# The last attention of a graph network: weights as products of stored factors, TensorE does all the adding

## What was changed

`prepare` now stores rows of 288 words: the features of each head with a 1.0 behind them, exp(s - m), exp(0.2(s - m)) and the score s itself, where m is a bound on all scores, from the norms of the score columns. An edge's weight is the larger of two products of a factor of the row and a factor of the receiving node. There is no running maximum and no rescaling. The product of row and weight covers the 1.0, so that the sum of the weights comes with it; TensorE adds all eight slots of every octet into one PSUM accumulation per tile. Weights, the factors of the tile and the normalised total are kept in PSUM. If the range of the scores needs it, the whole pass is repeated with other factors for a next band of 56 in the exponent, and a row keeps the first band whose sum suffices. The order in `prepare` is changed too: the first products come ahead of the second transposes, for every caller that normalises.

```diff
@@ prepare
+                def longest():
+                    dve.wait_ge(norm_in, 1)
+                    ch(dve.tensor_reduce(edge[:, 3:4], ps[:, 7, 0:H], AX, ALU.max))
+                    dve.sem_inc(bounded, 1)
+                def edges():
...
+                    ch(dve.tensor_scalar(bands_f[:, :], edge[:, 3:4], 2.0 / powers.SPAN, 1.0, ALU.mult, ALU.add))
...
                         dve.wait_ge(evacuated if copied_rows else multiplied, t + 1)
+                        if powers is not None:
+                            ch.add(dve.tensor_copy(out_rows[:, t, PW:PW + H], ps[:, 3 + j, width:width + H]))
...
+                    if i == 0 and norm:
+                        products(0)
+                        transposes(1)
+                        continue
...
+                def raises(i):
+                    if i == 0:
+                        act.wait_ge(edges_in, 1)
+                    act.wait_ge(taken, (i + 1) * U)
+                    act.activation(turn_rows(i, VW, VW + H), turn_rows(i, PW, PW + H), ACT.Exp, bias=edge[:, 0:1])
+                    act.activation(turn_rows(i, VW + H, PW), turn_rows(i, PW, PW + H), ACT.Exp, bias=edge[:, 1:2], scale=SLOPE).then_inc(raised, 1)
...
+                    act.activation(edge[:, 3:4], edge[:, 3:4], ACT.Sqrt, scale=1.004 * D).then_inc(edged, 1)
...
+                    if powers is not None:
+                        pool.wait_ge(raised, t // U + 1)
@@ attend_heads_beside_experts
-        p = ps[:, 7, 0:(SLOTS + 1) * H].rearrange("p (s h) -> p s h", h=H)
+        q = ps[:, 7, 0:2 * SLOTS * H].rearrange("p (s w) -> p s w", w=2 * H)
+        p = ps[:, 7, 2 * SLOTS * H:3 * SLOTS * H].rearrange("p (s h) -> p s h", h=H)
+        flat = ps[:, 7, 3 * SLOTS * H:3 * SLOTS * H + D]
+        mine = ps[:, 7, 3 * SLOTS * H + D:3 * SLOTS * H + D + 2 * H]
...
+        totals = lambda t: ps[:, bass.ds(5 + t % 2, 1), 0:VW].rearrange("p o n -> p (o n)")
@@ ScalarE: weights() and older_totals() go; per band
+                    act.activation(factors[:, :, :], factors[:, :, :], ACT.Exp).then_inc(raised, 1)
@@ TensorE
-                    for k in range(ADDED):
-                        ins = pe.matmul(totals(o), c.ident[:, :], rows_now[:, k, :, :].rearrange("p h d -> p (h d)"),
-                                        start=(k == 0), stop=opening and k == ADDED - 1)
-                    if not opening:
-                        when(pe, c, scaled, o)
-                        ins = pe.matmul(totals(o), c.ident[:, :], rows_now[:, SLOTS, :, :].rearrange("p h d -> p (h d)"),
-                                        start=False, stop=True)
+                    rows_now = weighed_rows(o + t)
+                    for k in range(SLOTS):
+                        ins = pe.matmul(totals(t), c.ident[:, :], rows_now[:, k, :, :].rearrange("p h d -> p (h d)"),
+                                        start=opening and k == 0, stop=closing and k == SLOTS - 1, skip_group_check=True)
                     ins.then_inc(summed, 1)
@@ VectorE
+                def weights_of(t, o, row):
                     when(dve, c, arrived, o + 1)
...
+                    ch(dve.tensor_tensor(q[:, :, :], buffer(o)[:, :, VW:PW], mine.unsqueeze(1).broadcast_to([P, SLOTS, 2 * H]), ALU.mult))
+                    ch(dve.tensor_reduce(p[:, :, :], q.rearrange("p s (a h) -> p s h a", a=2), AX, ALU.max))
                     if row is not None:
+                        ch(dve.tensor_tensor(p[:, :, :], p[:, :, :], mask_of(masks, row, H), ALU.mult))
+                def values_of(t, o, shared=False):
+                    rows_now = weighed_rows(o + t)
                     when(dve, c, summed, o + t + 1)
-                    ch.add(dve.tensor_copy(rows_now[:, 0:SLOTS, :, DH], weight))
-                    ch.add(dve.tensor_tensor(rows_now[:, 0:SLOTS, :, 0:DH], buffer(o)[:, :, 0:D].rearrange("p s (h d) -> p s h d", h=H),
-                                             weight.unsqueeze(3).broadcast_to([P, SLOTS, H, DH]), ALU.mult))
+                    ch(dve.tensor_tensor(rows_now, buffer(o)[:, :, 0:VW].rearrange("p s (h d) -> p s h d", h=H),
+                                         p[:, :, :].unsqueeze(3).broadcast_to([P, SLOTS, H, DH + 1]), ALU.mult))
                     if not shared:
                         dve.sem_inc(freed, 1)
-                    ch(dve.tensor_tensor(rows_now[:, 0:SLOTS - ADDED, :, :], rows_now[:, 0:SLOTS - ADDED, :, :], rows_now[:, ADDED:SLOTS, :, :], ALU.add))
                     dve.sem_inc(valued, 1)
@@ every engine: the pass over the tiles stands in a loop
+                with dve.Fori(0, bands) as b:
...
+                    tiles(dve, tile, step)
```

More of the change, by code:

```diff
@@ L1 @@
 from contextlib import ExitStack, contextmanager
+import math
 import concourse.bass as bass
@@ L891, in prepare @@
         ps = c.psum
+        if powers is not None:
+            edge = powers.edge
+            squares, bands_f, nobody = sb("squares", [P, KT, H]), sb("bands_f", [P, 1]), sb("nobody", [1, row_width])
+            squared, norm_in, bounded, edged, edges_in = (sem(n) for n in ("squared", "norm_in", "bounded", "edged", "edges_in"))
+            raised, blank, blank_in = (sem(n) for n in ("raised", "blank", "blank_in"))
+            turn_rows = lambda i, lo, hi: out_rows[:, i * U:(i + 1) * U, lo:hi]
         def xn_of(i, j):
@@ L938, in _ @@
                         ahead.load(sp)
+                if powers is not None:
+                    sp.wait_ge(blank, 1)
+                    sp.dma_start(rows[c.N:c.N + 1, :], nobody[:, :]).then_inc(blank_in, 16)
+                    sp.wait_ge(blank_in, 16)
                 if own is not None and place is None:
@@ L992, in weigh @@
                                                      prod[:, :].rearrange("p (h d) -> p h d", h=H), AX, ALU.add))
+                    if powers is not None:
+                        ch(dve.tensor_tensor(squares[:, :, :], w[:, :, width:width + H], w[:, :, width:width + H], ALU.mult))
+                        dve.sem_inc(squared, 1)
                     if transposed:
@@ L1031, in _ @@
                     ch.add(dve.memset(kept_rows[:, :].rearrange("p (t w) -> p t w", w=row_width)[:, :, row_width - 1:row_width], 1.0))
+                if powers is not None:
+                    ch(dve.memset(nobody[:, :], 0.0))
+                    dve.sem_inc(blank, 1)
                 if norm:
                     normalise(0)
+                if powers is not None:
+                    ch.add(dve.memset(out_rows[:, :, 0:VW].rearrange("p t (h d) -> p t h d", h=H)[:, :, :, DH:DH + 1], 1.0))
                 weigh()
@@ L1036, in _ @@
                     normalise(1)
+                if powers is not None:
+                    longest()
+                if vector_reads and norm:
+                    if powers is not None:
+                        edges()
+                    take(0)
                 for i in range(NB):
@@ L1039, in _ @@
                         normalise(i + 2)
-                    if vector_reads:
+                    if vector_reads and (i or not norm):
                         take(i)
@@ L1081, in products @@
                             free(i, j)
+                            if powers is not None and i == 0 and j == U - 1:
+                                pe.wait_ge(bounded, 1)
                             for k in range(KT):
@@ L1087, in _ @@
                 transposes(0)
+                if powers is not None:
+                    pe.wait_ge(squared, 1)
+                    for k in range(KT):
+                        ins = pe.matmul(ps[:, 7, 0:H], c.ones[:, :], squares[:, k, :], start=(k == 0), stop=(k == KT - 1))
+                    ins.then_inc(norm_in, 1)
                 if transposed:
@@ L1137, in _ @@
                 roots(1)
+                if powers is not None:
+                    act.wait_ge(bounded, 1)
+                    act.activation(edge[:, 3:4], edge[:, 3:4], ACT.Sqrt, scale=1.004 * D).then_inc(edged, 1)
                 for i in range(NB):
+                    if i == 0 and norm:
+                        products_out(0)
+                        if powers is not None:
+                            raises(0)
+                        roots(2)
+                        copies(1)
+                        continue
                     if i + 2 < NB:
@@ L1143, in _ @@
                     products_out(i)
+                    if powers is not None:
+                        raises(i)
             @block.gpsimd
@@ L1150, in _ @@
                 last_place = pool.to_reg(c.NT * P - 1)
+                if powers is not None:
+                    pool.wait_ge(blank_in, 16)
                 for t in range(c.NT):
@@ L2260, in closing_row, with attend_heads_beside_experts @@
     return SLOTS + ends % SLOTS + (ends // SLOTS - o + 65535) // 65536 * SLOTS
-def attend_heads_beside_experts(nc, c, name, table, base_row, rows, H, bias, tiny, router, w_in, b_in, w_out, b_out, out):
```

(159 more changed lines are left out.)

156 lines of the change are left out of this document (75 added, 81 removed).

## The computation

```python
def _L3_gnn_ref(x, edge_index, W, att_src, att_dst, bias):   # x: layer-normalised rows
    h = x @ W                                  # [N, heads, 32]
    a_src, a_dst = (h * att_src).sum(-1), (h * att_dst).sum(-1)
    e = leaky_relu(a_src[src] + a_dst[dst], 0.2)
    ex = exp(e - segment_max(e, dst)[dst])
    alpha = ex / (segment_sum(ex, dst)[dst] + 1e-16)
    out = segment_sum(h[src] * alpha, dst) + bias
    return relu(out)
...
x = x + _L3_gnn_ref(_layernorm(x), ...)
x = x + _L3_ffn_ref(_layernorm(x), ...)        # 8 experts of 256 hidden columns, best 2 of 8
```

## Baseline

| what | value |
|---|---|
| time, median of 3 (range) | 5001.35 us (5001.05 to 5002.32) |
| span of the profiled execution | 5004.7 us |
| first and last start of the gathers | 3600.9 and 4871.6 us |
| busy over the span: PE, DVE, ACT, POOL | 63%, 61%, 36%, 39% |
| 4000 to 4200 us: PE, DVE, ACT, POOL busy of 200 us | 130.48, 130.61, 81.95, 147.70 us |
| granted TensorE clock from 4000 to 4200 us | 0.82 |
| granted TensorE clock from 3600 to 3700 us | 0.59 |

### Its profile

One profiled execution on the slowest core, in us unless ns is written; L12 is line 12 of the kernel. 1 busy time (PEld: TensorE's weight loads), 2 busy tenths in 40 slices (PEclk: granted clock), 3 DMA queues, 4 the chain that ended last, 5 costly groups with the idle time before them and its releaser, 6 DMA issues. The chain is left out here.

```text
span 5004.7 us, 72580 instructions
## 1 busy us (share of the span) xinstructions
PE 3154.4 (63%) x16499; PEld 2329.9 (47%) x16500; DVE 3072.0 (61%) x7378; ACT 1801.8 (36%) x3688; POOL 1953.4 (39%) x1879
## 2 busy tenths in 40 slices
PE   0531065698798695377844799768244566666667
PEld 0431055586686584355632344456223344444445
DVE  8887687687688656244537754542456666666663
ACT  0143043476575121144421544322123443433332
POOL 1136400200200251677732000036377776766651
PEclk9999999899898697588977899889667788888889
DMA  1412244552552323211225454422443333333340
GB/s 33 78 20 45 19 169 197 182 158 83 192 157 82 115 65 107 93 37 37 42 58 201 148 174 159 155 82 66 142 99 98 98 95 84 92 85 86 80 73 22
DMA packets 316390, 501.29 MB, mean 100 GB/s; under 512 B 142854, under 2 KB 230989, under 8 KB 314152
## 3 DMA queue, kind: packets, MB, share of 16 engines
q1 hardware_dynamic: 188710, 259.82, 16.5%
q0 software_dynamic: 83376, 189.53, 14.8%
q10 hardware_dynamic: 44114, 50.05, 2.9%
HBM read 366.97 MB, written 137.50 MB: 101 GB/s over the span
## 5 line engine op out<-in xcount | busy, mean ns | idle before, releaser
L2399 POOL DMA_INDIRECT l3a_got<-rows,l3a_idx x832 | 909.3, 1093 | 372.1 <-issue 251.6
L2488 PE MATMUL ps<-l3a_v,ident 128*128 x1016 | 381.4, 539 | 514.6 <-DVEq L2631 513.0
L1660 PE MATMUL ps<-l0a_all_rows,l0a_w 128*128 128x257 f32 x2500 | 558.4, 384 | 40.8 <-DVE l0a_w L1769 39.7
L2488 PEld LDWEIGHTS ps<-l3a_v,ident 128*128 128x128 f32 x1016 | 257.6, 265 | 620.6 <-issue 565.4
L1660 PEld LDWEIGHTS ps<-l0a_all_rows,l0a_w 128*128 128x128 f32 x2500 | 472.9, 191 | 127.0 <-issue 57.4
L2070 PE MATMUL ps<-l2a_table,l2a_count 128*128 128x512 bf16 x1875 | 409.3, 381 | 38.2 <-ACT l2a_count L1995 38.2
L2861 POOL DMA_INDIRECT l1a_got<-rows,l1a_idx x336 | 335.6, 999 | 117.4 <-issue 117.4
L2434 ACT ACTIVATE l3a_v<-ps,l3a_older x816 | 186.1, 290 | 408.3 <-PE ps L2493 347.2
L2070 PEld LDWEIGHTS ps<-l2a_table,l2a_count 128*128 128x128 bf16 x1875 | 184.0, 98 | 263.8 <-issue 46.1
L2624 DVE TENSOR_TENSOR l3a_v<-l3a_got,ps 128x2048 f32 x127 | 290.5, 2287 | 1.1 <-issue 1.1
L2884 PE MATMUL ps<-xt,l1w_w 128*128 x640 | 194.6, 460 | 119.4 <-ACT l1a_h L2939 74.4
(11 more groups left out here) (1017 smaller groups left out, 6643.3 us busy)
## 6 DMA issues: line engine op xcount, KB each, us to landing
l0a_held<-counts SPq DMA_DIRECT2D x130, 640.0 KB
counts<-count_held SPq DMA_DIRECT2D x13, 3200.0 KB
l2a_held<-counts SPq DMA_DIRECT2D x65, 640.0 KB, 3.8
l3a_got<-rows,l3a_idx POOLq DMA_INDIRECT x832
l_y<-l1a_y_sb ACTq DMA_DIRECT2D x20, 640.0 KB, 3.2
l2a_table<-rows SPq DMA_DIRECT2D x16, 640.0 KB, 5.2
l2a_state<-l1a_fresh ACTq DMA_DIRECT2D x1, 9984.0 KB
l2a_seen<-l2a_state POOLq DMA_DIRECT2D x12, 768.0 KB, 6.0
```

The source lines that it names most:

```text
L1660: ins = pe.matmul(sums_of(n, k, D + 1), w[:, at, k * P:(k + 1) * P], all_rows[:, at, 1:RW], start=(at == 0), stop=(at == HI - 1))
L2399: pool.indirect_dma_start(out=got[:, at:at + RW], out_offset=None, in_=rows[:, :], in_offset=bass.IndirectOffsetOnAxis(ap=idx[:, a, k:k + ...
L2488: ins = pe.matmul(totals(o), c.ident[:, :], rows_now[:, k, :, :].rearrange("p h d -> p (h d)"), start=(k == 0), stop=opening and k == ADDE ...
```

## Timing with the edit

Run time went down by 3.3%.

| | before | after |
|---|---|---|
| time, median of 4 runs | 5001.84 us | 4837.49 us |
| range | 5001.05 to 5005.33 us | 4835.03 to 4840.63 us |
| span of the profiled execution | 5004.7 us | 4833.5 us |
| first and last start of the gathers | 3600.9 and 4871.6 us | 3604.4 and 4705.3 us |

The ratio is 0.9667 (95% interval 0.9655 to 0.9678): 3.3% faster, at 4,837 us inside the predicted range of 4,815 to 4,945 us.

What follows compares the result with a forecast made beforehand. GpSimd's gathers were taken to bound the last attention, with a floor of 1,082 us, 199 us under today; 199 - 45 (waits) - 15 (preparation) = about 139 us less, so 4,862 us, likely between 4,815 and 4,945 us.

Steps and rivals of the forecast that it cites:

- the gathers' floor: Last attention: 832 gathers at 1.30 us each (1.00 us plus 0.30 us issue) need 1,082 us, 199 us under today.
- the addition holds gathers up: Last attention: a gather meeting VectorE's 1.26 us addition of two SBUF operands takes 1.97 us, undisturbed 1.00 us.
- both delays: Last attention: gathers lengthened by VectorE's addition, and GpSimd's 120.4 us of waits for buffers VectorE frees; both shrink.
- the 160 us of the addition: VectorE in the last attention: keeps its large product and has slack, the addition alone being 127 x 1.26 = 160 us.
- TensorE's work: Last attention: eight slots added an octet, 2032 half-products; 1,000 us or a little more, just inside the gathers' floor.
- the waits left over: Last attention: some 45 us of waits remain beside the gathers' floor.
- Preparation: Gains exponentials, a bound and copies, and its order changes: about 15 us more.
- The tail: The experts' tail after the last gather: 130 us, stays.
- The strongest way to slower: Last attention: TensorE stays at 539 ns, 1,526 us of work, 185 us beyond today, 5,185 us; slower by over 0.2%: 0.11.
- The one pass over the tiles: Last attention: largest source score near 7 by the inputs' scales against a band of 56, so one pass.

## Afterwards

### Why the prediction was right, and which of its terms were off

**The main cause of the 164 us.** The last attention goes at the pace at which GpSimd issues 832 gathers, and the change removes two things that held these up. VectorE's addition of two operands in SBUF made the gathers that met it longer: 78.7 us of busy time is gone. And ScalarE rescaled TensorE's running total for every octet; the exponentials of the next octet stood behind that in ScalarE's program, VectorE waited for them, and buffers came free late: GpSimd's waits for buffers fell from 120.4 to 23.4 us. The measured pace after is 830.6 us of gathers and 247.9 us of issue, 1078.5 us, and 31.4 us of waits. How the 97.0 us of waits divide between the rescaling and the running maximum with its exponentials is shown only where TensorE did all the adding: there the rescaling was 135.7 us, and 40.8 us were left.

| gathers' busy us | their waits for freed buffers, us | time, us | kernel |
|---|---|---|---|
| 909.3 | 120.4 | 5,001.84 | before: addition and rescaling |
| 834.4 | 199.9 | 5,013.54 | before, addition moved to TensorE, rescaling kept |
| 835.7 | 115.0 | 4,922.43 | the same, half of TensorE's additions left out (half of the edges are missing from the sums) |
| 835.0 | 64.2 | 4,873.26 | addition moved to TensorE, rescaling left out (earlier octets are missing from the sums) |
| 903.6 | 29.0 | 4,917.55 | after, addition back on VectorE |
| 1031.2 | none | 5,009.35 | after, the octet's weights in SBUF |
| 830.6 | 23.4 | 4,837.49 | after |

**Right: the bound and the gathers' floor.** The prediction took the stage to be paced by gathers of 1.00 us with 0.30 us of issue, and put the floor at 832 x 1.30 = 1,082 us; 1,078.5 was measured. With half of TensorE's additions left out, the kernel after gets only 15 us faster (4,822.24 us), so that it is not TensorE that paces.

**Right: the addition holds gathers up.** Put back into the kernel after, it costs 80 us, 73.0 of them in the gathers themselves. That the cause is the place of the operands, not VectorE's load, is shown by the run in which only the octet's weights were moved from PSUM to SBUF: the large product took 2.36 us instead of 2.35, the gathers grew by 200.6 us, and the time was 5,009.35 us. The weights stood in PSUM before the change already, so that the large product is no part of the gain; it would have become a loss. The Trainium skill (SBUF — State Buffer, "Who interferes with whom") states that a VectorE instruction with two SBUF inputs contends with a GpSimd instruction that reads SBUF, as the second input comes through a shared read interface. By that rule a gather, which reads its indices from SBUF, waits; these traces agree, with 1.89 us beside an addition and 2.84 us beside the product against 1.00 us. The same section of the Trainium skill tells of a tensor_tensor that did not stall DMA; for the gathers here the measurement decides, and they are held up.

**Right as a whole, not part by part.** The prediction said that deleting the addition, the rescaling and the running maximum together would shrink both delays, and named the 160 us of the addition as slack that VectorE wins. The parts do not add up one by one. The addition moved to TensorE alone gained nothing (5,013.54 us, against 5,004.07 us for the kernel before measured beside it): the 74.9 us that the gathers won came back as 79.5 us of waits, though VectorE was spared the addition. TensorE's four further additions lengthen the loop with the rescaling, and VectorE waited 218.0 us for ScalarE's exponentials instead of 88.5 us. Without the rescaling that wait is 45.8 us, TensorE can do all the adding, and buffers are freed in time. The other way round, with the addition left on VectorE and the rescaling and the maximum gone, the gain is 86.5 us. So it was not VectorE's slack that freed the buffers. The prediction did not name the loop, and that its sum came out although it did not price it is in part luck: the change removes the loop too.

**Terms that were too large.** The prediction had TensorE's work fill the gathers' time nearly to the end, 1,000 us or a little more, and put the waits left over at 45 us. The direction was right: with half of TensorE's additions left out, the waits for buffers fall from 23.4 to 7.0 us. The size was not: the waits are 31.4 us, of which 8.0 is one wait for indices, and TensorE is busy for 933 us from 3600 us to the end. Its sums took 434 ns an instruction, 548.5 us, instead of 539 ns. From 4000 to 4200 us the granted clock, a mean over stretches at 2.4 and at 1.2 GHz, rose from 0.82 to 0.93 as TensorE was busy for 165.51 us instead of 130.48; with half of the additions left out of the kernel after, it is 0.83 there and a sum takes 507 ns. Preparation was put at 15 us more; all that lies ahead of the first gather became 3.5 us longer. The tail, taken as unchanged, is 4.9 us shorter. By the spans of the profiled runs 171.2 us were won against 139 forecast: 169.8 instead of 199 - 45 = 154 us between the first and the last gather, 11.5 us less of preparation, and the tail. The medians show 164 us.

**The strongest way to slower did not come.** It had TensorE stay at the 539 ns that its sums took before, and so take over the pace; denser work brought 434 ns. The one pass over the tiles that was taken from the inputs' scales is borne out by 832 gathers.

### What to carry to other kernels

Where GpSimd's gathers set the pace, look for every long VectorE instruction with two operands in SBUF, and move one operand to PSUM: in these runs the instruction got no faster (2354 against 2360 ns), but the gathers beside it did. Before work is moved to an engine with idle time, see whether it stands in a loop there that the next turn waits for; idle time in the average is no room in a loop. Two hindrances that each hold the same engine up are tried together and apart: here the addition alone showed no gain, the rescaling and the running maximum alone about half of it (86.5 of 164 us).

### What the runs showed of the hardware that was not expected

A gather that begins while VectorE runs an instruction with two SBUF operands ends 0.87 us after that instruction: 4245.00 + 1.89 against 4244.76 + 1.26 us, 4256.72 + 2.84 against 4256.33 + 2.36 us, and in the kernel before 4250.89 + 1.97 against 4250.73 + 1.26 us. In these three traces all 356 gathers that took over 1.05 us beside the addition or the product end 0.86 to 0.89 us after it. So a held gather loses what the instruction had still to run, less the 0.13 us by which 0.87 us is shorter than its own 1.00 us. Which gathers are held depends on the order: those that had begun before the instruction, or up to 0.04 us after its start, took 1.00 us, and from 0.05 us on they were held, as long as more than 0.13 us of the instruction was left. VectorE's instruction is not made longer by a gather that is under way (the additions took 1257 to 1312 ns in the kernel after with the addition put back). The cost grows faster than the instruction's length: 73.0 us / 127 = 0.57 us for 1.26 us, 200.6 us / 127 = 1.58 us for 2.36 us, about its length less 0.7 to 0.8 us.
